# Weighing seven eighths of the scores under a provisional maximum, and the last eighth in PSUM banks of its own

## What was changed

The new rows and the chunks 0 to 6 are exponentiated under the maximum over these eight units only. The last chunk is exponentiated under the final maximum, which takes in its own scores too. The order of weighing becomes chunks 0 to 6, new rows, last chunk (`unit(p)`), and the last chunk is weighed into `PL`, the two banks that held the odd chunks' scores. At the end the sum in `PV` is multiplied by `fade / sum` (`fade` is exp of provisional less final maximum) on ScalarE (`scale_first`), and the sum in `PL` by `1 / sum` and added to it on VectorE (`add_last`). TensorE transposes the first unit between the two halves of the last chunk's scoring; the first unit is no longer handled per tile of queries. `totals(1)` moves from behind the fourth unit's weighing into the fifth's, and the eighth step on the FFN weights comes before the second chunk's values instead of behind them. The declarations of the new buffers and semaphores are left out here.

```diff
@@ -28,7 +28,7 @@
 SW = 4 * P + 5
 UNITS = 12
 PU = CPB + 1
-PN = PU + 1
+LAST = CPB - 1
 
 
 def perceiver_layer(nc, x, ctx, ctxT, consts, small, xwq, xwk, xwv, xwo, awq, awk, awv, awo,
...
@@ -136,16 +138,10 @@
         ps = es.enter_context(nc.psum_tensor("ps", [P, 8, 512], fp32))
         half = [ps[:, 0:4, :], ps[:, 4:8, :]]
         S = [ps[:, 0:2, :], ps[:, 2:4, :]]
-        TPb = [s.rearrange("p a (k q) -> p (a k) q", q=L) for s in S]
+        TP = [s.rearrange("p a (k q) -> p (a k) q", q=L) for s in S]
         PV = ps[:, 6:8, :]
 
-        def tp_of(u, q):
-            if u == 0:
-                return ps[:, q, :].rearrange("p (k n) -> p k n", n=P)
-            return TPb[u % 2][:, :, q * P:(q + 1) * P]
-
-        def tp_block(u, tiles):
-            return TPb[u % 2] if len(tiles) == QT else tp_of(u, tiles[0])
+        PL = S[1]
 
         TOT = ps[:, 4, 0:UNITS]
 
...
@@ -428,8 +426,14 @@
             api.tensor_tensor(dst[:, :, 0, :, :], src[:, :, 0, :, :], src[:, :, 1, :, :], ALU.add).then_inc(done, 1)
             api.tensor_tensor(dst[:, :, 1, :, :], src[:, :, 0, :, :], src[:, :, 1, :, :], ALU.subtract).then_inc(done, 1)
 
-        def parts(b, u, q=QT - 1):
-            return PN * b + (q + 1 if u == 0 else u + 2)
+        def unit(p):
+            return p if p < LAST else (CPB, LAST)[p - LAST]
+
+        def place(u):
+            return (u + 1) % PU
+
+        def parts(b, p):
+            return PU * b + p + 1
 
         def item(b, j, val):
             return 16 * b + 8 * val + j
@@ -544,10 +548,10 @@
 
             PASS = ((0, 0), (0, 1), (1, 0))
 
-            def score(s, b, keys, n):
+            def score(s, b, keys, n, tiles=range(QT)):
                 if s >= 2:
                     pe.wait_ge(raw_ready, 2 * (s - 1))
-                for q in range(QT):
+                for q in tiles:
                     for c in range(DC):
                         for j, (u, v) in enumerate(PASS):
                             last = nc.tensor.matmul(S[s % 2][:, q, 0:n], qT[u][:, c, b * L + q * P:b * L + (q + 1) * P],
@@ -555,28 +559,34 @@
                                                     stop=(c == DC - 1 and j == 2))
                     last.then_inc(scores, 1)
 
-            def transpose_probs(b, u, tiles=range(QT)):
-                pe.wait_ge(probs_ready, parts(b, u, tiles[-1]))
+            def transpose_probs(b, p):
+                pe.wait_ge(probs_ready, parts(b, p))
+                if p == 1:
+                    pe.wait_ge(raw_ready, 2 * (2 + CPB * (b + 1)))
+                u = unit(p)
                 for t in range(KT if u < CPB else 2):
-                    for q in tiles:
+                    for q in range(QT):
                         block_of = sraw[:, u, q, t * P:(t + 1) * P] if u < CPB else oraw[:, b, q, t * P:(t + 1) * P]
-                        last = nc.tensor.transpose(tp_of(u, q)[:, t, :], block_of, ident)
+                        last = nc.tensor.transpose(TP[p % 2][:, t, q * P:(q + 1) * P], block_of, ident)
                 last.then_inc(pT_full, 1)
 
-            def weigh(b, u, tiles=range(QT)):
-                pe.wait_ge(pT_lo, parts(b, u, tiles[-1]))
-                if u == 0 and b and tiles[0] == 0:
+            def weigh(b, p, blocks=None):
+                u = unit(p)
+                n = KT if u < CPB else 2
+                pe.wait_ge(pT_lo, parts(b, p))
+                if p == 0 and b:
                     pe.wait_ge(a_norm, QT)
-                for t in range(KT if u < CPB else 2):
+                sums = PL if u == LAST else PV
+                for t in blocks or range(n):
                     if u < CPB and t % 2 == 0:
                         pe.wait_ge(val_lo, 2 * (CPB * b + u) + t // 2 + 1)
-                    for q in tiles:
+                    for q in range(QT):
                         for j, (m, v) in enumerate(PASS):
                             vals = kv[u % 2][v][:, t, :] if u < CPB else vn[v][:, 2 * b + t, :]
-                            last = nc.tensor.matmul(PV[:, q, :], pT[u % 2][m][:, t, q * P:(q + 1) * P], vals,
-                                                    start=(u == 0 and t == 0 and j == 0),
-                                                    stop=(u == CPB and t == 1 and j == 2))
-                if tiles[-1] == QT - 1:
+                            last = nc.tensor.matmul(sums[:, q, :], pT[p % 2][m][:, t, q * P:(q + 1) * P], vals,
+                                                    start=(p in (0, PU - 1) and t == 0 and j == 0),
+                                                    stop=(p >= PU - 2 and t == n - 1 and j == 2))
+                if t == n - 1:
                     last.then_inc(pv_done, 1)
 
             def totals(n):
@@ -615,21 +625,29 @@
             for b in range(B):
                 for j in range(CPB):
                     pe.wait_ge(key_lo, CPB * b + j + 1)
-                    score(2 + CPB * b + j, b, kv[j % 2], CH)
-                    if b and j == CPB - 1:
+                    if b and j == 1:
+                        pe.wait_ge(a_norm, QT)
+                    if j < LAST:
+                        score(2 + CPB * b + j, b, kv[j % 2], CH)
+                    else:
+                        score(2 + CPB * b + j, b, kv[j % 2], CH, (0,))
+                        transpose_probs(b, 0)
+                        score(2 + CPB * b + j, b, kv[j % 2], CH, (1,))
+                    if b and j == LAST:
                         totals(2)
-                transpose_probs(b, 0, (0,))
-                transpose_probs(b, 0, (1,))
-                weigh(b, 0, (0,))
+                weigh(b, 0, range(0, 2))
                 transpose_probs(b, 1)
-                weigh(b, 0, (1,))
-                for u in range(1, PU):
-                    if u + 1 < PU:
-                        transpose_probs(b, u + 1)
-                    weigh(b, u)
-                    if b == 0 and u == 3:
+                weigh(b, 0, range(2, KT))
+                for p in range(1, PU):
+                    if p + 1 < PU:
+                        transpose_probs(b, p + 1)
+                    if b == 0 and p == 4:
+                        weigh(b, p, range(0, 2))
                         totals(1)
-                    if b and u == 5:
+                        weigh(b, p, range(2, KT))
+                    else:
+                        weigh(b, p)
+                    if b and p == 5:
                         acc_transposes(0)
 
             pe.wait_ge(wo_lo, DC)
@@ -846,8 +864,10 @@
                     act.wait_ge(full, fulls_before(3 + i))
                 elif val and j < 2:
                     act.wait_ge(scores, 2 * (2 + CPB * b + CPB - 2 + j + 1))
-                elif val or j < 2:
-                    act.wait_ge(pv_done, PU * (b if val else b - 1) + (j if val else CPB + j) - 1)
+                elif val:
+                    act.wait_ge(pv_done, PU * b + j - 1)
+                elif j < 2:
+                    act.wait_ge(pv_done, PU * (b - 1) + (LAST, PU)[j])
                 else:
                     act.wait_ge(scores, 2 * (2 + CPB * b + j - 2 + 1))
                 for s in halves:
@@ -859,32 +879,36 @@
             def values_high(b, j, halves=range(2)):
                 item_high(b, j, 1, halves)
 
-            def exponent(b, u, tiles=range(QT)):
-                for q in tiles:
-                    if u == 0:
-                        act.wait_ge(bias_ready, QT * b + q + 1)
+            def exponent(b, p):
+                u, final = unit(p), int(p == PU - 1)
+                if p == 0 or final:
+                    act.wait_ge(bias_ready, 2 * b + final + 1)
+                if final:
+                    for q in range(QT):
+                        nc.scalar.activation(fade[:, b, q:q + 1], rmax[:, b, 0, q:q + 1], ACT.Exp, bias=mbias[:, b, 1, q:q + 1],
+                                             scale=XSCALE).then_inc(faded, 1)
+                for q in range(QT):
                     s = sraw[:, u, q, :] if u < CPB else oraw[:, b, q, :]
-                    last = nc.scalar.activation(s, s, ACT.Exp, bias=mbias[:, b, q:q + 1], scale=XSCALE,
-                                                accum_out=rsum[:, b, q, u:u + 1])
+                    last = nc.scalar.activation(s, s, ACT.Exp, bias=mbias[:, b, final, q:q + 1], scale=XSCALE,
+                                                accum_out=rsum[:, b, q, place(u):place(u) + 1])
                 last.then_inc(probs_ready, 1)
 
-            def probs_high(b, u, tiles=range(QT)):
-                act.wait_ge(pT_full, parts(b, u, tiles[-1]))
-                if u >= 2:
-                    act.wait_ge(pv_done, PU * b + u - 1)
-                kts = KT if u < CPB else 2
-                cols = slice(tiles[0] * P, (tiles[-1] + 1) * P)
-                nc.scalar.copy(pT[u % 2][0][:, 0:kts, cols], tp_block(u, tiles)[:, 0:kts, :]).then_inc(pT_hi, 1)
+            def probs_high(b, p):
+                act.wait_ge(pT_full, parts(b, p))
+                if p >= 2:
```

(103 more changed lines are left out.)

## What the kernel has to compute

```python
k = concatenate([k_cache, k_new], axis=1)      # 4096 + 256 rows; k_cache = v_cache = ctx
v = concatenate([v_cache, v_new], axis=1)
scores = einsum('bqd,bkd->bqk', q, k) * scale
attn = softmax(scores, axis=-1)
out = einsum('bqk,bkd->bqd', attn, v)
return einsum('bqd,ed->bqe', out, wo)          # added to x; LayerNorm and linear attention follow
```

## Baseline

| | before |
|---|---|
| time, median of 3 | 458.77 us |
| profiled execution, its own time | 459.74 us |
| its span | 457.9 us |
| TensorE matmul busy | 416.8 us (91%) |
| VectorE busy | 338.1 us (74%) |
| ScalarE busy | 223.5 us (49%) |
| chain that ended last | TensorE 68%, VectorE 23%, ScalarE 4% |
| mean granted TensorE clock | 0.966 of full speed |

### Its profile

How to read it: one execution, slowest core, us unless ns; L and a number is a source line. 1 busy time by engine, 2 the same in 40 slices (tenths; PEclk the granted TensorE clock), 3 DMA queues, 4 the chain that set the end, 5 groups by cost and what they waited for, 6 DMA issues and landing times.

```text
span 457.9 us, 5819 instructions
## 1 busy us (share of the span) xinstructions
PE 416.8 (91%) x2288; PEld 328.1 (72%) x2288; DVE 338.1 (74%) x469; ACT 223.5 (49%) x335; POOL 82.9 (18%) x66
## 2 busy tenths in 40 slices
PE   5999999989989999989999999999957695999696
PEld 4888988867778888877888878878635442665573
DVE  5424599969978879659998682237987879999952
ACT  2557433357756455668675602335551352445162
POOL 2640000000000000001700523000000119863900
PEclk9799999999999999999999999999987979999889
DMA  7955057766554777537554200000000000000001
GB/s 222 417 234 183 2 183 276 275 213 247 183 185 156 269 280 298 198 119 303 220 186 177 92 1 0 1 0 1 3 0 1 0 1 0 1 11 16 23 2 46
DMA packets 9243, 57.52 MB, mean 126 GB/s; under 512 B 1024, under 2 KB 1280, under 8 KB 2688
## 3 DMA queue, kind: packets, MB, share of 16 engines
q1 hardware_dynamic: 8064, 48.76, 28.8%
q10 hardware_dynamic: 1152, 8.39, 4.7%
HBM read 56.10 MB, written 1.05 MB: 125 GB/s over the span
## 4 chain that ended last, share of the span: by engine, by line
PE 68%; DVE 23%; ACT 4%; issue 3%; DMA 1%; SPq 0%; POOL 0%; DVEq 0%; ACTq 0%
PE ps L553 20%; PE ps L576 16%; PE ps L327 14%; DVE wst L429 4%; PE ps L563 3%; DVE wst L1285 3%; DVE wst L428 2%; PE ps L599 2%; PE ps L789 2%; DVE asum L1169 2%; PE ps L770 2%; PE ps L749 2%; DVE arena L1127 2%; DMA x_sb<-in_x 1%; PE ps L665 1%
## 5 line engine op out<-in xcount | busy, mean ns | idle before, releaser
L854 ACT CAST arena<-stage 128x1024 fp32r<-128x1024 f32 x64 | 64.2, 1048 | 74.2 <-PE ps L553 47.1
L576 PE MATMUL ps<-arena,pT 128*128 128x512 f32 x408 | 97.5, 394 | 0.4 <-DVE pT L1149 0.4
L553 PE MATMUL ps<-arena 128*128 128x512 f32 (+1 forms) x432 | 93.4, 377 | 0.0
L553 PEld LDWEIGHTS ps<-arena 128*128 128x128 f32 x432 | 77.9, 188 | 15.0
L576 PEld LDWEIGHTS ps<-arena,pT 128*128 128x128 f32 x408 | 75.3, 188 | 15.7 <-DVE pT L1149 0.7
L327 PE MATMUL ps<-arena 128*128 128x512 f32 x288 | 67.2, 393 | 0.0
L327 PEld LDWEIGHTS ps<-arena 128*128 128x128 f32 x288 | 54.5, 190 | 11.2
L352 DVE TENSOR_TENSOR arena<-ps,arena 128x512 fp32r<-128x512 f32 x24 | 16.3, 690 | 47.6 <-ACT arena L346 47.6
L1127 DVE TENSOR_TENSOR arena<-stage,arena 128x1024 fp32r<-128x1024 f32 x32 | 41.0, 1312 | 8.3 <-ACT arena L854 8.3
L513 POOL TENSOR_TENSOR arena<-wo_raw,arena 128x512 fp32r<-128x512 f32 x4 | 9.4, 2386 | 182.7 <-ACT arena L949 182.7
L1119 DVE TENSOR_TENSOR arena<-stage,arena 128x1024 fp32r<-128x1024 f32 x32 | 37.7, 1220 | 3.1 <-ACT arena L854 3.1
(11 more groups left out here) (130 smaller groups left out, 585.8 us busy)
## 6 DMA issues: line engine op xcount, KB each, us to landing
stage<-in_ctxT SPq DMA_DIRECT2D x16, 1024.0 KB, 4.9
stage<-in_ctx SPq DMA_DIRECT2D x16, 1024.0 KB, 4.8
wst<-in_ffn_gate SPq DMA_DIRECT2D x4, 1024.0 KB, 11.0
wst<-in_ffn_up ACTq DMA_DIRECT2D x4, 1024.0 KB, 5.7
wst<-in_ffn_down ACTq DMA_DIRECT2D x4, 1024.0 KB, 5.3
x_sb<-in_x SPq DMA_DIRECT2D x4, 256.0 KB, 3.6
wst<-in_xattn_wq SPq DMA_DIRECT2D x2, 512.0 KB, 7.5
wst<-in_xattn_wk SPq DMA_DIRECT2D x1, 1024.0 KB, 5.0
```

What stands on the lines that cost most here:

```text
L553: last = nc.tensor.matmul(S[s % 2][:, q, 0:n], qT[u][:, c, b * L + q * P:b * L + (q + 1) * P], keys[v][:, c, :], start=(c == 0 and j == 0) ...
L576: last = nc.tensor.matmul(PV[:, q, :], pT[u % 2][m][:, t, q * P:(q + 1) * P], vals, start=(u == 0 and t == 0 and j == 0), stop=(u == CPB a ...
L854: nc.scalar.copy(kv[i % 2][0][:, 2 * s:2 * s + 2, :], KSRC[i % 2][:, 2 * s:2 * s + 2, :]).then_inc(kv_hi, 1)
```

## On the chip

Faster: a run takes 0.83% less time than it did.

| | after | before, beside it |
|---|---|---|
| time, median | 454.88 us | 458.74 us |
| lowest to highest | 454.12 to 456.06 us | 458.47 to 459.27 us |
| ratio (95% interval) | 0.9917 (0.9893 to 0.994) | |
| profiled execution, its own time | 454.12 us | 459.74 us |
| its span | 452.3 us | 457.9 us |

A second, later comparison of the same two kernels gave a smaller gain: 455.41 us against 457.82 us, ratio 0.9951 (0.993 to 0.9971). Times are medians; the ratios go by all the times of both kernels and need not be the quotient of the two medians.

A forecast was written before the change was run, and what follows sets the result against it. The prediction took TensorE to bound the kernel through scoring and weighing, with only its gaps able to move. Its terms summed as 458.8 - 4.6 + 2.1 = 456.3 us, range 454.3 to 458.4 us.

The forecast's parts named there:

- the sum of the weights moved one unit later: In batch 0's weighing, totals move behind a further unit of weighing, which should empty TensorE's 1.3 us wait for weight sums.
- four waits for exponentials: At the end of each batch's scoring, TensorE's four waits for exponentials shrink from 4.4 to about 1.1 us.
- the first half of the last chunk's scoring: TensorE scores half the last chunk, 12 products, at most 2.9 us, hiding a 2.9 us path; 0.4 us wait left per batch.
- The end: End of batch 1: weight copy and VectorE's subtraction start about 2.5 us later, delaying LayerNorm and a split; 2.1 us charged.
- The seam of the batches: Between the batches, late keys and the final addition just fit under the first chunk's 5.4 us of scoring; nothing charged.

## Afterwards

### Why the prediction was right

The forecast was 456.3 us, a gain of 2.5 us made of 4.6 us of waits of TensorE that vanish and 2.1 us given back at the end of batch 1. The time was 454.88 us against 458.74 us, and 455.41 against 457.82 us in a second comparison (ratios 0.9917 and 0.9951). Both lie in the range. The mechanism was right in its terms; the main cause of the measured gain is not the part that names the change. From the first product of the scoring to the first product of the round after the attention the kernel went from 216.80 to 214.64 us, 2.16 us less: 1.44 us from a moved sum and 3.0 us from the provisional maximum, less 2.33 us lost at the end.

**The main cause: the sum of the weights moved one unit later.** TensorE waited 1.28 us for VectorE's last sum of weight magnitudes before it could add up the weights' totals, in the middle of batch 0's weighing. The kernel before with nothing but this sum moved took 455.64 us against 458.12 us (ratio 0.9944, 0.9923 to 0.9966), as much as the whole change within the intervals; in its profile batch 0 is 1.44 us shorter, batch 1 and the end are as before, and the remainder of its 2.5 us lies in stages that the move does not touch. The kernel after with the sum put back took 459.26 us against 458.12 us: over all its times no gain was left (ratio 1.0004, 0.9981 to 1.0026). The forecast had 1.3 us for this term; it measured 1.44 us.

**The provisional maximum pays in the batches nearly what I said, and gives it back.** I held that four waits for exponentials of 4.4 us, where TensorE turns from scoring a batch to weighing it, would shrink to 1.1 us, 3.3 us gained. With the sum in its old place the batches are 1.88 and 1.14 us shorter than before: 3.0 us. That the two numbers lie so close is in part luck. None of the four waits is listed any more: from a batch's first product to the weighing of its second unit the two batches together gained 4.2 us (54.45 to 52.01 and 54.30 to 52.55). Behind that they lost 1.2 us again, which I did not foresee; part of it are two waits for split probabilities, 0.70 and 0.35 us, where before there was one, of 0.45 us. I gave the first half of the last chunk's scoring as what hides the exponential. The second half matters as much: the cast and the subtraction that split the first unit's probabilities run under it. With that unit's transposes put behind all the scores, TensorE waited 2.36 and 2.23 us for the split probabilities, and the kernel took 461.37 us against 458.12 us.

**The end: right cause, size too small.** I charged 2.1 us because the last chunk, now weighed last, frees its buffer late, so that a weight's cast and VectorE's subtraction fall into the LayerNorm's way. The stretch from the first output product (the first product with `wo`) to the next round went from 12.89 to 15.22 us, 2.33 us. I had the cast start 2.5 us later; it started 3.85 us later, since on ScalarE it also stands behind the scaling of the first sum, which ends 1.5 us behind the start of the first output product. With that subtraction cut to 2 columns the stretch took 13.96 us, and TensorE's wait fell from 2.07 to 0.81 us; the remaining wait is ended by ScalarE's casts in front of the split that the product needs. What the sum lacked is the clock: in a second profile of the same kernel the 12 products behind that wait took 4.28 us instead of 3.04, at a granted clock of 0.68 from 258.90 to 263.00 us, and the stretch took 16.69 us. So the end costs 2.3 us or 3.8 us, and by these stages the provisional maximum alone is worth between 0.7 us gained (3.0 less 2.3) and 0.8 us lost, where the forecast had 1.2 us gained (3.3 less 2.1). The eighth step on the FFN weights, which the change moves too, has no run of its own.

**The seam of the batches: nearly right.** I charged nothing for the final addition before batch 1's second chunk; TensorE idled 0.22 us there, until just behind the end of that addition (157.19 us, the product at 157.29).

**What the first comparison showed beyond that was not the change's.** From the first product of the scoring to the first product of the round after the attention, the change gave 2.16 us in one profile and 1.25 us in the other (216.80 us before, 214.64 and 215.55 after). The first comparison's 3.9 us hold more. Behind that stretch the same code took 185.55 to 188.34 us over eight profiles, 187.19 us in that of the kernel before and 185.64 and 188.09 us in the two of the kernel after: a swing of 2.8 us, larger than the effect. So it is partly luck that the times surround the forecast's 2.5 us of gain: the own stretch gave less in both profiles, and 1.7 us of the first comparison's 3.9 stand outside it. The second comparison's 2.4 us lie nearer to the own stretch's gains.

### What to carry to other kernels

A small sum or reduction that TensorE does in passing for another engine stands in TensorE's queue like any product: put it where the other engine is surely done, which here was worth at least as much as the rewrite around it. Before a unit is moved to the end of a stage, look at which buffer it holds and what is loaded into that buffer next: of the 3.0 us won in the batches, 2.3 us or more were given back at the end, where one weight's cast and subtraction came too late. When a change is worth half a per cent, cut the profile at the same instructions before and after and compare the stage, since the stages it does not touch moved by more.

### What the runs showed of the hardware

**A wait of 2.1 us can cost 1.5 us more in the clock.** Behind TensorE's waits of 2.1 to 2.2 us, 12 products of 128x512 took 4.28 to 4.61 us where 3.0 us is the time at full clock: in the second profile of the kernel after, in the kernel with the sum put back and, twice, in that with the transposes behind the scores; the granted clock over these products was 0.62 to 0.68 of full speed, which is the lower level (1.2 GHz) for part of the time. Behind waits of 0.8 us they took 3.02 us. It is not bound to happen: the first profile of the kernel after had the same wait of 2.07 us and kept its clock, and so did a wait of 2.36 us in batch 0 (3.04 us). The Trainium skill (TensorE: Matmul & The Clock Gate, Part 1) says that the gate watches activity in a free-running way that does not start with the kernel; that two profiles of one kernel differ here (1.00 and 0.90 over the stretch) would fit that, but no run here tests it.

**VectorE's smallest operations took about seven times as long beside GpSimd.** The row sums' operations on 128x2 elements, in batch 0 and, while GpSimd subtracts, in batch 1 (timeline of the kernel after):

```profile
150.48 0.16 DVE L1190 TENSOR_TENSOR lsum<-lsum,fade 128x2 f32<-128x2 f32 x1
...
246.34 6.52 POOL L520 TENSOR_TENSOR arena<-stage,arena 128x512 fp32r<-128x512 f32 x4 [27.81 <-ACT arena L978]
...
248.09 1.05 DVE L1190 TENSOR_TENSOR lsum<-lsum,fade 128x2 f32<-128x2 f32 x1
249.18 1.21 DVE L1192 TENSOR_TENSOR lsum<-lsum,rsum 128x2 f32<-128x2 f32 x1
250.42 0.17 DVE L1194 RECIPROCAL lres<-lsum 128x2 f32<-128x2 f32 x1
```

Those with two inputs in SBUF take 1.05 and 1.21 us, against 0.16 in batch 0; the reciprocal with one input takes 0.17. The Trainium skill (SBUF — State Buffer, SBUF: two separate sides) says that a GpSimd operation that reads SBUF and a VectorE operation with two SBUF inputs take turns on a shared pair of ports, each for a whole instruction; the rows agree. Here the scaling of the first sum (ScalarE line 911) waited for these operations until 251.67 us, behind the last weighing. The output products hid this from the next transposes, but not from ScalarE: the weight's cast and the casts behind it followed the scaling without a gap, and with the subtraction cut to 2 columns it was the last of these casts that VectorE, and so TensorE, waited for. What the delay costs is not shown; no run takes it away.
